# A two-layer graph network on eight cores: column sums moved to VectorE, stationary operands made in steps, row pieces asked for by SyncE

## Chip, cores and metric

The kernel runs on the 8 cores of one Trainium2 chip. The cores share nothing: each computes 512 of the 4096 output rows, from its own rotated copy of the inputs, and each has five engines that run their own instruction streams: TensorE (PE; its weight loads are shown as PEld), VectorE (DVE), ScalarE (ACT), GpSimd (POOL) and SyncE (SP), which only asks for transfers. The metric is the device time of the slowest core, in microseconds (us), as the median of several runs.

## What is computed

```
# x: (4096, 256), adj: (4096, 4096), about 0.1% off-diagonal entries, positive diagonal
deg  = adj.sum(1); dinv = (deg + 1) ** -0.5
x1   = layernorm(x + relu(dinv[:, None] * (adj + I) * dinv[None, :] @ x @ weight))
a, b = adj @ x1, adj @ x1                                     # layer 2, both types share adj
gates = sigmoid(concat([a, x1]) @ Wa.T + ba), sigmoid(concat([b, x1]) @ Wb.T + bb)
h    = x1 @ W_sa
e    = where(adj != 0, exp(-leaky_relu(s_left[:, None] + s_right[None, :])), 0)
x_a  = (e / (e.sum(1) + 1e-5)) @ h;   x_b = adj @ (x1 @ W_gcnb) + b_gcnb
out  = layernorm(x1 + sigmoid(gates[0] * x_a + gates[1] * x_b))
```

## The kernel before

**Layout.** adj is cut into 8 chunks of 512 destination rows (index `i`) and 32 tiles of 128 source rows. Each core computes layer 1 for all nodes, since layer 2 needs all of x1, and layer 2 for its own 512 rows. Everything is float32; a product is made of three TensorE products of rounded parts: high x high, high x low, low x high.

**Units and phases.** The work is a list `UNITS`. A unit of kind L is a block of adj^T: one chunk by two source tiles (128x1024 values, 512 KB), multiplied with the scaled features of these tiles. L units run in seven phases (`PHASES`): 0 to 5 take four source tiles each and phase 6 the last eight, and each phase runs over all 8 chunks, two units per chunk. ScalarE makes the high part of a block (`high`, L1017, into part_hi), VectorE the low part (`low`, L708, into part_lo), TensorE does 12 matmuls of 512 columns (`unit`, L555), and after a chunk VectorE adds the two result banks into `agg` (`keep`, L720 and L722). There are six buffers for raw blocks (`raw`), and six for the parts. A unit of kind Y multiplies x with the first weight for four later tiles (`y_batch`, L628), from transposed features (`load_xt`). Phase 6 also runs the rest of layer 1 and layer 2 behind its products (units A and E).

**Stationary operands.** The scaled features `dinv * y` of a phase's tiles are the stationary operands `sta_hi` (ScalarE, `stationary_high`, L1024) and `sta_lo` (VectorE, `stationary_low`, L752). For them the degrees of these tiles must be known. They come in two parts. The right part, columns from the phase's first tile on, is read again from HBM as 128-row pieces of up to 1024 columns (`row_pieces`, 64 in all, four buffers) and summed by ScalarE (`row_sum`, L1002). The left part is summed from blocks that pass anyway: GpSimd adds them element by element into `deg_left` (`left_sum`, L1149), or TensorE sums them with ones (`chunk_sum`, for chunk k+1 in phases 0 and 1); TensorE then sums over partitions (`left_degrees`, L589 and L592). VectorE adds both (`degrees`, L742 and L745), GpSimd takes the power -0.5 (`roots`, L1158). `AHEAD = 3` sets how many units before the end of a phase `degrees` for the next phase stands; TensorE waits at the beginning of a phase until all its low tiles are made.

**The start.** Phase 0 needs the whole column sums of the first four tiles. The 16 pairs of tiles of chunk 0 (`START_SUMS`, 512 KB each) are loaded first, 24 to 31 and 0 to 3 into the raw buffers and the rest into memory that is free until later ("stays"), and are also the blocks of the units of chunk 0 in later phases. Ten pairs are summed on TensorE with eight one-column matmuls each (`start_degrees`, L604), six are added up by VectorE (`start_add`, L824) and then summed by eight more (L613).

**Order of the work.** Every engine's stream is written out by hand in the order of `UNITS`; semaphores make an engine wait. Within one engine nothing passes a wait. `load_block` on SyncE waits until the six-buffer place is free: low part made (`lo_ready`), and for summed blocks also `sums_done` of GpSimd. Row pieces were asked for by ScalarE in a second hardware queue (L985), each when the piece four before it has been summed.

## Time and profile before

| | |
|---|---|
| median of 3 runs | 590.83 us (590.31 to 591.84) |
| the profiled execution | 589.55 us |
| its span on the slowest core (core 1) | 587.4 us |
| spans of the others | 577.1 to 584.8 us |
| busy on core 1: PE, DVE, ACT, POOL | 537.9, 435.2, 310.5, 258.2 us |
| moved by DMA on core 1 | 119.14 MB, 203 GB/s over the span |

The times below count from the first instruction of the core's span. A profile line gives the source line, the engine, the operation, what is written from what, and how often; "idle before" is the time in which the engine did nothing ahead of it, with what ended that. The chain of waits is followed back from the last instruction to what released each step; "issue" there is time for which the profile shows no wait. PEclk is the granted clock of TensorE as a share of 2.4 GHz: 0.5 is the lower level, 1.2 GHz.

### The profile page before, as it was taken

The numbers are of one execution on the slowest core, as the hardware profiler recorded it, in microseconds if no ns is written. First come the engines' busy times: TensorE is split into PE (matmuls) and PEld (weight loads), VectorE is DVE, ScalarE is ACT, GpSimd is POOL, SyncE is SP. The second block draws the span as 40 slices with busy tenths as digits, with TensorE's granted clock in tenths as the row PEclk, the third lists the DMA queues.
The fourth block names the chain that finished last, engine by engine and source line by source line (L and its number), as shares of the span: only waits on it lengthen the run. The fifth ranks groups of instructions, "written<-read, shape, count | busy, mean of one in ns | idle before, by whom it ended". The sixth has DMA issues, their size and how long they took to land.

```text
span 587.4 us, 6969 instructions; the slowest of 8 cores (577.1 to 587.4 us)
## 1 busy us (share of the span) xinstructions
PE 537.9 (92%) x2482; PEld 451.1 (77%) x2482; DVE 435.2 (74%) x577; ACT 310.5 (53%) x425; POOL 258.2 (44%) x197
## 2 busy tenths in 40 slices
PE   2997896999999999997999999999989999989794
PEld 2996685788878878886887888788778777867683
DVE  2612556888699689699668846758999998898835
ACT  2101756636685575373347536446585395857501
POOL 0103262799899689557409201035330716417001
PEclk9655897999999999998999999999999999999798
DMA  8992999879889688784967827595252372420000
GB/s 212 348 306 45 277 303 306 286 231 337 276 250 308 242 269 249 253 259 130 311 201 233 275 79 274 191 355 200 73 214 97 127 270 73 144 72 1 1 0 36
DMA packets 31106, 119.14 MB, mean 203 GB/s; under 512 B 4064, under 2 KB 5088, under 8 KB 27488
## 3 DMA queue, kind: packets, MB, share of 16 engines
q1 hardware_dynamic: 21856, 88.29, 43.7%
q10 hardware_dynamic: 9216, 30.41, 17.7%
q8 instruction: 19, 0.31, 0.2%
q14 instruction: 15, 0.12, 0.1%
HBM read 118.17 MB, written 0.52 MB: 202 GB/s over the span
## 4 chain that ended last, share of the span: by engine, by line
PE 57%; issue 17%; DMA 7%; POOL 7%; DVE 5%; ACT 3%; POOLq 1%; SPq 1%; DVEq 1%; ACTq 0%
PE bank_a L555 26%; PE bank_l L555 25%; DMA pieces<-in_rows 5%; POOL deg_left L1166 5%; PE bank_e L628 3%; DVE part_lo L708 2%; DMA raw<-in_blocks 2%; DVE agg L722 1%; PE bank_e L555 1%; SPq L467 1%; ACT pieces L1059 1%; PE bank_t L589 1%; POOL rstd L1180 1%; POOL deg_left L1172 1%; DVEq L772 1%
## 5 line engine op out<-in xcount | busy, mean ns | idle before, releaser
L708 DVE TENSOR_TENSOR part_lo<-raw,part_hi 128x1024 fp32r<-128x1024 f32 (+1 forms) x110 | 175.6, 1619 | 49.3 <-ACT part_hi L1017 48.7
L1017 ACT ACTIVATE part_hi<-raw 128x1024 fp32r<-128x1024 f32 (+1 forms) x110 | 134.4, 1241 | 82.9 <-POOL raw L1136 26.9
L1149 POOL TENSOR_TENSOR deg_left<-deg_left,raw 128x512 f32<-128x512 f32 x88 | 148.0, 1682 | 21.3 <-DMA raw<-in_blocks 8.8
L555 PE MATMUL bank_l<-part_hi,sta_hi 128*128 128x512 f32 x288 | 115.8, 403 | 15.7 <-issue 8.0
L555 PE MATMUL bank_l<-part_hi,sta_lo 128*128 128x512 f32 x288 | 113.7, 395 | 3.3 <-DVE sta_lo L752 3.3
L555 PE MATMUL bank_a<-part_hi,sta_hi 128*128 128x512 f32 x272 | 107.9, 397 | 8.0 <-DVE part_lo L708 8.0
L555 PE MATMUL bank_l<-part_lo,sta_hi 128*128 128x512 f32 x288 | 113.6, 395 | 0.0
L555 PE MATMUL bank_a<-part_lo,sta_hi 128*128 128x512 f32 x272 | 107.0, 393 | 0.0
L555 PE MATMUL bank_a<-part_hi,sta_lo 128*128 128x512 f32 x272 | 106.8, 393 | 0.0
L1166 POOL TENSOR_TENSOR deg_left<-deg_left,nodes 128x256 f32<-128x256 f32 x32 | 35.3, 1134 | 97.9 <-ACT deg_left L1041 97.9
L555 PEld LDWEIGHTS bank_l<-part_hi,sta_hi 128*128 128x128 f32 x288 | 54.9, 191 | 30.0 <-issue 13.8
L1002 ACT ACTIVATE pieces<-pieces 128x1024 f32<-128x1024 f32 (+1 forms) x64 | 62.0, 968 | 15.0 <-DMA pieces<-in_rows 15.0
L555 PEld LDWEIGHTS bank_a<-part_hi,sta_hi 128*128 128x128 f32 x272 | 51.7, 190 | 20.2 <-issue 6.2
L555 PEld LDWEIGHTS bank_l<-part_hi,sta_lo 128*128 128x128 f32 x288 | 54.9, 191 | 15.9 <-DVE sta_lo L752 4.1
L555 PEld LDWEIGHTS bank_l<-part_lo,sta_hi 128*128 128x128 f32 x288 | 55.2, 192 | 11.0
L1158 POOL TENSOR_TENSOR dinv<-degp,half 128x4 f32<-128x4 f32 (+1 forms) x7 | 11.4, 1630 | 113.7 <-DVE degp L745 81.9
L555 PEld LDWEIGHTS bank_a<-part_hi,sta_lo 128*128 128x128 f32 x272 | 51.8, 190 | 11.0
L555 PEld LDWEIGHTS bank_a<-part_lo,sta_hi 128*128 128x128 f32 x272 | 51.8, 190 | 10.6
L752 DVE SCALAR_TENSOR_TENSOR sta_lo<-nodes,dinv,sta_hi 128x256 fp32r<-128x256 f32 x32 | 36.3, 1196 | 11.5 <-ACT sta_hi L1024 11.5
L1136 POOL TENSOR_TENSOR raw<-raw,eye_sb 128x128 f32<-128x128 f32 x32 | 30.1, 964 | 24.2 <-DMA raw<-in_blocks 22.7
L1024 ACT ACTIVATE sta_hi<-nodes,dinv 128x256 fp32r<-128x256 f32 x32 | 13.6, 499 | 51.1 <-POOL dinv L1158 51.1
L722 DVE TENSOR_TENSOR agg<-bank_l,agg 128x512 f32<-128x512 f32 x52 | 33.7, 681 | 8.6 <-PE bank_l L555 7.9
(145 smaller groups left out, 744.8 us busy)
## 6 DMA issues: line engine op xcount, KB each, us to landing
raw<-in_blocks SPq DMA_DIRECT2D x90, 512.0 KB, 5.8
pieces<-in_rows ACTq DMA_DIRECT2D x52, 512.0 KB, 6.2
raw<-in_blocks SPq DMA_DIRECT2D x16, 1024.0 KB, 6.5
raw<-in_own SPq DMA_DIRECT2D x8, 1024.0 KB, 4.8
nodes<-in_xt SPq DMA_DIRECT2D x6, 512.0 KB, 6.2
nodes<-in_blocks SPq DMA_DIRECT2D x6, 512.0 KB, 15.5
pieces<-in_rows ACTq DMA_DIRECT2D x12, 256.0 KB, 6.0
stay<-in_blocks SPq DMA_DIRECT2D x4, 512.0 KB, 18.9
```

The lines of the kernel that those rows point to most:

```text
L555: ins = pe.matmul(banks[h][:], sta[:, s, h * P:(h + 1) * P], mov[:, cols], start=first and n == 0, stop=last and n == len(order) - 1)
L628: ins = pe.matmul(banks_of(u)[j // 2][:, (j % 2) * D:(j % 2 + 1) * D], sta[:, at], mov[:, h, :], start=h == 0 and m == 0, stop=h == H - 1 ...
L708: dve.tensor_tensor(part(part_lo, u), source(u), part(part_hi, u).bitcast(F32), ALU.subtract).then_inc(lo_ready, 1)
L722: dve.tensor_tensor(agg[:, u.i, h, :], banks[h][:], agg[:, u.i, h, :], ALU.add).then_inc(kept[h], 1)
L752: ins = dve.scalar_tensor_tensor(out=sta_lo[:, slot_of(t), :], in0=nodes[:, t, :], scalar=dinv[:, t:t + 1], in1=sta_hi[:, slot_of(t), :].b ...
L1002: act.activation(piece, piece, ACT.Copy, accum_out=deg_parts[:, st, w:w + 1]).then_inc(row_done, 1)
L1017: act.activation(part(part_hi, u), source(u), ACT.Copy).then_inc(hi_ready, 1)
L1024: ins = act.activation(sta_hi[:, slot_of(t), :], nodes[:, t, :], ACT.Copy, scale=dinv[:, t:t + 1])
L1136: ins = pool.tensor_tensor(square, square, eye_sb[:], ALU.add)
L1149: ins = pool.tensor_tensor(to, p, q, ALU.add)
L1158: pool.tensor_tensor(dinv[:, a:b], degp1[:, a:b], half[:, 0:b - a], ALU.pow).then_inc(dinv_ready, 1)
L1166: pool.tensor_tensor(val[:, r, :], val[:, r, :], nodes[:, RT * c + r, :], ALU.add).then_inc(added, 1)
```

## The change

Three things are changed together.

1. VectorE adds 13 of the 16 first pairs instead of 6; TensorE keeps pairs 2, 4 and 5. The last two pairs (14, 15) are added in halves of 512 columns into a second, smaller sum `start_rest`; TensorE sums the wide sum when 11 pairs are in it, and the rest at the end.
2. `stationary_high` is made in two halves and `stationary_low` in four quarters, which stand between the last units of a phase; `AHEAD = 3` becomes `AHEADS = [3, 4, 5, 5, 5, 5]`, per phase. In phase 0 the first unit waits for the first pair of tiles, the second unit for the other. Row pieces and Y units come correspondingly earlier, and the four products for `a_rep` move from the end of phase 3 to the seventh unit of phase 4.
3. The row pieces are asked for by SyncE, between the block loads and in the order in which ScalarE sums them.

```
-AHEAD = 3
+AHEADS = [3, 4, 5, 5, 5, 5]
+STA_HIGH = {3: (1, 1), 4: (2, 1), 5: (3, 2)}
+STA_LOW = {3: (1, 1, 1, 1), 4: (2, 1, 1, 1), 5: (3, 2, 1, 1)}
-        self.by_dve = n in (1, 3, 6, 8, 10, 12)
+        self.by_dve = n not in (2, 4, 5)
...
-            of_phase.insert(9 + 4 * m, Unit("Y", b=b))
+            of_phase.insert(8 + 3 * m, Unit("Y", b=b))
...
+            def load_row(r):
+                st, _, c0, c1 = r
+                n = ROW_INDEX[r]
+                if n >= PIECES:
+                    sp.wait_ge(row_done, n - PIECES + 1)
+                sp.dma_start(pieces[:, n % PIECES, 0:c1 - c0], rows[st * P:(st + 1) * P, c0:c1]).then_inc(row_in[n % PIECES], 16)
...
-                    if what == "unit" and step.kind in "LA" and not step.stays and not (k == 0 and step.i == 0):
+                    if what == "row":
+                        load_row(step)
+                    elif step.kind in "LA" and not step.stays and not (k == 0 and step.i == 0):
                         load_block(step)
...
+                if u.n == START[0] + 1:
+                    pe.wait_ge(sta_ready, 2)
...
-                pe.wait_ge(dve_summed, sum(s.by_dve for s in START_SUMS))
+                pe.wait_ge(dve_summed, sum(s.by_dve for s in START_SUMS) - 2)
...
+                pe.wait_ge(dve_summed, sum(s.by_dve for s in START_SUMS))
+                for r in range(RT):
+                    ins = pe.matmul((bank_l + bank_a)[r][:, 0:1], start_rest[:, r * P:(r + 1) * P], ones[:, 0:1], start=False, stop=True)
...
-            def stationary_low(k):
+            def stationary_low(k, quarter):
                 a, b = PHASES[k]
-                dve.wait_ge(stahi_ready, k + 1)
-                for t in range(a, b):
+                mine = range(a + quarter * (b - a) // 4, a + (quarter + 1) * (b - a) // 4)
+                dve.wait_ge(stahi_ready, mine[-1] // 2 + 1)
+                for t in mine:
...
+                one, two = source(s)[:, 0:CHUNK], source(s)[:, CHUNK:]
+                if s.n == len(START_SUMS) - 2:
+                    dve.tensor_tensor(start_rest, one, two, ALU.add).then_inc(dve_summed, 1)
+                else:
+                    dve.tensor_tensor(start_rest, start_rest, one, ALU.add)
+                    dve.drain()
+                    dve.tensor_tensor(start_rest, start_rest, two, ALU.add).then_inc(dve_summed, 1)
...
-                    if u.n == START[k + 1] - 1:
-                        stationary_low(k + 1)
+                    for quarter, before in enumerate(STA_LOW[AHEADS[k]]):
+                        if u.n == START[k + 1] - before:
+                            stationary_low(k + 1, quarter)
...
-                        if step.n == START[k + 1] - 1:
-                            stationary_high(k + 1)
+                        for half, before in enumerate(STA_HIGH[AHEADS[k]]):
+                            if step.n == START[k + 1] - before:
+                                stationary_high(k + 1, half)
...
-                    if u.n == START[k + 1] - AHEAD + 1:
+                    if u.n == START[k + 1] - AHEADS[k] + 1:
                         roots(k + 1)
```

On VectorE's stream at the start, before (agg is where start_sum lies; raw, nodes and stay hold the pairs; nodes<-bank is a kept Y result):

```order
L830 COPY nodes<-bank_e 128x512 x2
L824 TENSOR_TENSOR agg<-raw 128x1024
L830 COPY nodes<-bank_t 128x512 x2
L708 TENSOR_TENSOR part_lo<-raw,part_hi 128x1024 x2
L824 TENSOR_TENSOR agg<-agg,nodes 128x1024 x3
L824 TENSOR_TENSOR agg<-agg,stay 128x1024
L739 COPY degp<-bank_l 128x1 x2
L739 COPY degp<-bank_a 128x1 x2
L752 SCALAR_TENSOR_TENSOR sta_lo<-nodes,dinv,sta_hi 128x256 x4
```

and now, in the same place:

```order
L844 TENSOR_TENSOR agg<-raw 128x1024
L858 COPY nodes<-bank_e 128x512 x2
L858 COPY nodes<-bank_t 128x512 x2
L844 TENSOR_TENSOR agg<-agg,raw 128x1024
L725 TENSOR_TENSOR part_lo<-raw,part_hi 128x1024 x2
L844 TENSOR_TENSOR agg<-agg,nodes 128x1024 x6
L844 TENSOR_TENSOR agg<-agg,stay 128x1024 x2
L848 TENSOR_TENSOR agg<-stay 128x512
L850 TENSOR_TENSOR agg<-agg,stay 128x512
L852 TENSOR_TENSOR agg<-agg,stay 128x512
L756 COPY degp<-bank_l 128x1 x2
```

Five adds of pairs have become ten, with three half-width adds behind them, all ahead of the copy of the degrees.

On SyncE's queue after the transposed features, before (raw, nodes and stay from in_blocks are first the 16 pairs, then blocks):

```order
L467 DMA raw<-in_blocks 128x1024 x6
L465 DMA nodes<-in_blocks 128x1024 x6
L465 DMA stay<-in_blocks 128x1024 x4
L457 DMA raw<-in_blocks 128x1024 x20
L435 DMA nodes<-in_xt 128x1024
```

and now (pieces are the row pieces):

```order
L477 DMA raw<-in_blocks 128x1024 x6
L475 DMA nodes<-in_blocks 128x1024 x6
L475 DMA stay<-in_blocks 128x1024 x4
L436 DMA pieces<-in_rows 128x1024 x3
L467 DMA raw<-in_blocks 128x1024
L436 DMA pieces<-in_rows 128x512
L467 DMA raw<-in_blocks 128x1024
L436 DMA pieces<-in_rows 128x1024
```

Where 20 blocks stood in a row, row pieces now stand between them, and each from the fifth on waits for a sum of ScalarE.

On VectorE's stream at the end of phase 1, before:

```order
L742 TENSOR_REDUCE degp<-deg_parts 128x4
L745 TENSOR_TENSOR degp<-degp,bank_t 128x4
L708 TENSOR_TENSOR part_lo<-raw,part_hi 128x1024 x2
L752 SCALAR_TENSOR_TENSOR sta_lo<-nodes,dinv,sta_hi 128x256 x4
L722 TENSOR_TENSOR agg<-bank_l,agg 128x512 x2
L708 TENSOR_TENSOR part_lo<-nodes,part_hi 128x1024 x2
```

and now:

```order
L759 TENSOR_REDUCE degp<-deg_parts 128x4
L762 TENSOR_TENSOR degp<-degp,bank_t 128x4
L725 TENSOR_TENSOR part_lo<-raw,part_hi 128x1024
L739 TENSOR_TENSOR agg<-bank_a,agg 128x512 x2
L725 TENSOR_TENSOR part_lo<-raw,part_hi 128x1024
L770 SCALAR_TENSOR_TENSOR sta_lo<-nodes,dinv,sta_hi 128x256
L725 TENSOR_TENSOR part_lo<-raw,part_hi 128x1024
L770 SCALAR_TENSOR_TENSOR sta_lo<-nodes,dinv,sta_hi 128x256 x3
L739 TENSOR_TENSOR agg<-bank_l,agg 128x512 x2
L725 TENSOR_TENSOR part_lo<-nodes,part_hi 128x1024 x2
```

The degrees stand one unit earlier, and one of the four low tiles has moved ahead of the phase's last low half.

## Rows read from the trace of the kernel before

**Rows 1.** Chain of waits in order of time, phase 0: start us, us, what

```profile
79.69 12.67 DMA pieces<-in_rows
...
111.08 5.44 PE bank_a L555 x24
116.52 1.14 issue
```

**Rows 2.** Stretches of core 1: busy us (instructions) per engine, granted clock, DMA share, GB/s

```profile
20.00:35.00 15.00, 15.00 (x74) 15.00 (x73) 7.70 (x7) 2.12 (x2) 1.02 (x3) 0.51 1.00 323
...
60.00:80.00 20.00, 18.61 (x75) 15.28 (x76) 9.85 (x10) 14.65 (x25) 4.85 (x4) 0.88 0.97 296
```

**Rows 3.** Timeline of core 1, the start: start us, us, engine, line, operation [idle before]

```profile
28.46 1.23 DVE L824 TENSOR_TENSOR agg<-agg,nodes 128x1024 f32<-128x1024 f32 x1 [1.82 <-DMA nodes<-in_blocks]
...
31.91 1.23 DVE L824 TENSOR_TENSOR agg<-agg,stay 128x1024 f32<-128x1024 f32 x1 [2.22 <-DMA stay<-in_blocks]
...
50.78 0.99 PE L604 MATMUL bank_l<-ones_r,stay 128*128 128x1 f32 x4
51.63 0.99 PE L604 MATMUL bank_a<-ones_r,stay 128*128 128x1 f32 x4
...
55.88 5.45 DVE L752 SCALAR_TENSOR_TENSOR sta_lo<-nodes,dinv,sta_hi 128x256 fp32r<-128x256 f32 x4 [2.87 <-ACT sta_hi L1024]
...
61.38 1.22 PE L555 MATMUL bank_l<-part_hi,sta_lo 128*128 128x512 f32 x2 [3.35 <-DVE sta_lo L752]
...
67.55 0.39 PE L555 MATMUL bank_a<-part_hi,sta_hi 128*128 128x512 f32 x1
```

**Rows 4.** Chain of waits in order of time, the later boundaries

```profile
167.98 1.21 issue
...
216.84 1.26 issue
218.10 5.72 PE bank_l L555 x24
...
265.75 3.00 issue
268.76 7.33 PE bank_l L555 x24
...
371.55 1.03 issue
```

**Rows 5.** Timeline of GpSimd on core 1, phases 1 to 3

```profile
112.21 2.73 POOL L1149 TENSOR_TENSOR deg_left<-deg_left,raw 128x512 f32<-128x512 f32 x2 [0.16 <-issue]
...
157.33 1.93 POOL L1158 TENSOR_TENSOR dinv<-degp,half 128x4 f32<-128x4 f32 x1 [1.27 <-DVE degp L745]
...
206.25 1.93 POOL L1158 TENSOR_TENSOR dinv<-degp,half 128x4 f32<-128x4 f32 x1 [4.74 <-DVE degp L745]
...
255.04 1.02 POOL L1158 TENSOR_TENSOR dinv<-degp,half 128x4 f32<-128x4 f32 x1 [11.06 <-DVE degp L745]
```

**Rows 6.** Timeline of VectorE on core 1, three boundaries

```profile
161.04 5.71 DVE L752 SCALAR_TENSOR_TENSOR sta_lo<-nodes,dinv,sta_hi 128x256 fp32r<-128x256 f32 x4 [1.52 <-ACT sta_hi L1024]
...
264.53 3.00 DVE L859 TENSOR_SCALAR nodes<-ones_r,a_sb 128x128 f32<-128x128 f32 x4
...
365.83 3.25 DVE L752 SCALAR_TENSOR_TENSOR sta_lo<-nodes,dinv,sta_hi 128x256 fp32r<-128x256 f32 x8 [2.52 <-ACT sta_hi L1024]
```

**Rows 7.** The page's groups: line, engine, operation xcount | busy us, mean ns | idle before

```profile
L708 DVE TENSOR_TENSOR part_lo<-raw,part_hi 128x1024 fp32r<-128x1024 f32 (+1 forms) x110 | 175.6, 1619 | 49.3 <-ACT part_hi L1017 48.7
L1017 ACT ACTIVATE part_hi<-raw 128x1024 fp32r<-128x1024 f32 (+1 forms) x110 | 134.4, 1241 | 82.9 <-POOL raw L1136 26.9
...
L1002 ACT ACTIVATE pieces<-pieces 128x1024 f32<-128x1024 f32 (+1 forms) x64 | 62.0, 968 | 15.0 <-DMA pieces<-in_rows 15.0
```

**Rows 8.** The page's DMA issues: what, queue, xcount, KB each, us to landing

```profile
raw<-in_blocks SPq DMA_DIRECT2D x90, 512.0 KB, 5.8
...
stay<-in_blocks SPq DMA_DIRECT2D x4, 512.0 KB, 18.9
```

More of the change, by code:

```diff
@@ L242, in phase_steps @@
     start = ROWS_AFTER if k == 0 else 0
-    room = len(units) - AHEAD - start
+    room = len(units) - (AHEADS[k] if k < LAST else 0) - start
     for j, u in enumerate(units):
@@ L675, in _ @@
                         score_setup()
-                    if j == len(units) - AHEAD - 2 and PHASES[k + 1][0] >= FIRST_SUMMED * RT:
+                    if j == len(units) - AHEADS[k] - 2 and PHASES[k + 1][0] >= FIRST_SUMMED * RT:
                         left_degrees(k + 1)
-            pe.wait_ge(sta_ready, LAST + 1)
+            pe.wait_ge(sta_ready, TILES // 2)
             for q, u in enumerate(UNITS[START[LAST]:]):
@@ L736, in degrees @@
                 if k == 0:
-                    dve.wait_ge(pe_summed, sum(not s.by_dve for s in START_SUMS))
+                    dve.wait_ge(pe_summed, sum(not s.by_dve for s in START_SUMS) + 1)
                     for r in range(RT):
@@ L823, in start_add @@
                 dve.drain()
-                dve.tensor_tensor(start_sum, source(first) if s.done == 2 else start_sum, source(s), ALU.add).then_inc(dve_summed, 1 + (s.done == 2))
+                if s.n < len(START_SUMS) - 2:
+                    dve.tensor_tensor(start_sum, source(first) if s.done == 2 else start_sum, source(s), ALU.add).then_inc(dve_summed, 1 + (s.done == 2))
+                    return
+                one, two = source(s)[:, 0:CHUNK], source(s)[:, CHUNK:]
[5 more added lines that the diff above has]
+                    dve.tensor_tensor(start_rest, start_rest, two, ALU.add).then_inc(dve_summed, 1)
             def keep_early(u):
@@ L836, in _ @@
             start_add(mine[0], mine[0])
+            start_add(mine[1], mine[0])
             keep_early(UNITS[0])
[L838 removed]
             keep_early(UNITS[1])
+            start_add(mine[2], mine[0])
             low(UNITS[START[0]])
             low(UNITS[START[0] + 1])
[L842 removed]
+            for s in mine[3:]:
                 start_add(s, mine[0])
             degrees(0)
[L845 removed]
+            for quarter in range(4):
+                stationary_low(0, quarter)
             for k in range(LAST):
@@ L980, in _ @@
         def _(act):
-            def load_row(n):
-                st, _, c0, c1 = ROWS[n]
-                if n >= PIECES:
-                    act.wait_ge(row_done, n - PIECES + 1)
-                act.dma_start(pieces[:, n % PIECES, 0:c1 - c0], rows[st * P:(st + 1) * P, c0:c1]).then_inc(row_in[n % PIECES], 16)
-            loaded = PIECES
-            def load_rows(upto):
-                nonlocal loaded
-                for n in range(loaded, min(upto, len(ROWS))):
-                    load_row(n)
-                loaded = max(loaded, upto)
             def row_sum(r):
@@ L1017, in high, with stationary_high @@
                 act.activation(part(part_hi, u), source(u), ACT.Copy).then_inc(hi_ready, 1)
-            def stationary_high(k):
+            def stationary_high(k, half):
                 a, b = PHASES[k]
-                act.wait_ge(dinv_ready, k + 1)
-                act.wait_ge(y_kept, sum(batch[0] <= k for batch in BATCHES))
-                for t in range(a, b):
+                mine = range(a + half * (b - a) // 2, a + (half + 1) * (b - a) // 2)
+                if half == 0:
+                    act.wait_ge(dinv_ready, k + 1)
+                act.wait_ge(y_kept, sum(batch[1] <= mine[-1] for batch in BATCHES))
+                for t in mine:
                     ins = act.activation(sta_hi[:, slot_of(t), :], nodes[:, t, :], ACT.Copy, scale=dinv[:, t:t + 1])
-                ins.then_inc(stahi_ready, 1)
+                    if t % 2:
+                        ins.then_inc(stahi_ready, 1)
             def keep_y(b):
@@ L1074, in _ @@
                 high(u)
-            stationary_high(0)
-            for n in range(PIECES):
-                load_row(n)
-            after = 0
+            stationary_high(0, 0)
+            stationary_high(0, 1)
             def keep_chunk_row(k):
```

34 lines of the change are left out of this document (15 added, 19 removed).

## The prediction

> **What bounds the kernel now.** I read the page's chain of waits first, then the same chain in order of time, then stretches and engines where it stops being TensorE, all on core 1, the slowest. Half of the chain is TensorE's dense products at one unit (a chunk by two source tiles) in 2.72 us: 24 matmuls, two units, in 5.44 [rows 1]. From the second phase on TensorE waits for almost nothing; the time to win lies in three places.
>
> *The start.* From 17.5 to 52.62 us (51.63 + 0.99) TensorE makes degree column sums, at the half clock: the granted clock is 0.51 in 20 to 35 us, that is the 1.2 GHz level [rows 2, 3]. A group of four recorded instructions takes 0.85 us (50.78 to 51.63), and a pair of tiles four such groups, 3.4 us, while pairs land every 1.72 us (28.46 to 31.91 is two pairs) [rows 3]. So the sums are late by TensorE's rate, not by the loads. The chain that follows (degrees, root, high and low stationary parts) ends in a wait of 3.35 us for the low part, and unit 2 begins only at 67.55 [rows 3].
>
> *Phase 0.* From 55 us on row pieces are summed by ScalarE as they come. The DMA engines are 97% busy at 296 GB/s, 305 if full [rows 2]; in the chain a row piece keeps ScalarE, and everything behind it there, for up to 12.67 us, and the phase ends at 116.52 with a gap of 1.14 [rows 1].
>
> *The boundaries.* Gaps of 1.21, 1.26, 3.00 and 1.03 us; after the 3.00 the first 24 matmuls take 7.33 instead of 5.72, the cost of a fallen clock [rows 4]. What ends last at each is VectorE: four low tiles at once, then a kept result, then the low half of the next phase's first block. GpSimd is near its limit too: it sums blocks for the left degrees without a pause from 112.21 and was free only 1.27 us before the root at 157.33 and 4.74 us before the one at 206.25, but 11.06 before that at 255.04 [rows 5].
>
> **The change part by part.**
>
> *Degree sums.* VectorE takes 13 of 16 pairs. One add of a pair costs 1.23 us, less than the 1.72 between landings [rows 3], so it keeps up and the last landing decides. The pair at 31.91 is the 13th; three more land by 31.91 + 3 x 1.72 = 37.1. The last pair is folded in halves, two adds of about 0.65 (half of 1.23) with drains: 38.5. TensorE then has four matmuls, two groups of 0.85: 40.3; its eight on the wide sum (3.4 us) run before that. End of the sums 52.62 to 40.3: **-12.3**. VectorE was idle there, and GpSimd has only four diagonal adds, so nothing else pays.
>
> *Stationary in steps, phase 0.* TensorE no longer waits for four low tiles; the first unit needs one pair, the second unit the other. The wait of 3.35 goes, and up to 0.9 more as the first high pair is enough: unit 2 begins at 67.55 - 12.3 - 3.35 - 0.6 = **51.3**. The low tiles get cheaper: four took 5.45 with GpSimd summing beside them [rows 3], but eight took 3.25 with GpSimd idle [rows 6], 0.41 each, and in the new order of the queue no block that GpSimd sums is asked for before a row piece has been summed.
>
> *SyncE's queue.* All 64 row issues leave ScalarE's queue (its issues overlapped its work, so nothing is won there) and stand between the block loads. First three row pieces and a block follow the start's pairs; the fifth piece waits until ScalarE has summed the first, at about 45 us, when the six transfers ahead of it have just landed. So the transfers hardly pause. Left to move for phase 0 are 14 blocks of 512 KB, 12 pieces of 512 and 4 of 256: 14.7 MB, at 305 GB/s 48.2 us, the last at 37.1 + 48.2 = 85.3. The last three blocks land 1.72 apart but are used 2.72 apart, each after 1.24 on ScalarE and 1.62 on VectorE [rows 7]: 85.3 - 3.4 + 2.9 + 3 x 2.72 = 93.0. TensorE alone could not be done before 51.3 + 14 x 2.72 = 89.4, so both limits are near. This first boundary keeps its three units of lead and all four low tiles at the last unit, so the gap of 1.14 stays: phase 1 begins at **94.1** instead of 117.66 (-23.5). Behind a row wait in the queue now stand the block loads of the following units and the transposed node loads; they are asked for about four units ahead, 11 us of TensorE, against a landing of 5.8 when little is queued [rows 8], so I cost that at nothing; without the cover it is the rival below.
>
> *Phases 1 and 2: GpSimd.* Its work is the same, but it starts later against TensorE: the first block it sums in phase 1 comes seven transfers after 85.3, at 97.4 (before, it was there early, and GpSimd began 112.21 - 117.66, 5 us ahead of the phase; now 3 us behind). From there to the readiness for the third phase's root took 206.25 - 4.74 - 112.21 = 89.3 us [rows 5]; again so, that root ends at 97.4 + 89.3 + 1.9 = 188.6. From a root's end to the next phase's first matmul was 169.19 - 159.26 = 9.9 us [rows 4, 5]; spreading the low tiles takes some off, but two low halves now stand between them; 9.9 to 11.4, I take 10.9: phase 3 begins at 199.5, against 218.10: **-18.6**. By TensorE alone it would be 94.1 + (51.5 - 1.2) + (48.9 - 1.3) = 192.0. If GpSimd's adds, 2.73 for two where VectorE is idle [rows 5], went at that pace, it would not be late at all; that is the other end. I take 89.3, because VectorE is as busy as it was.
>
> On that sharing of time there is a row and a rule. Four low tiles took 5.71 us beside GpSimd's sums, 1.43 each, against 0.41 without [rows 6]. The Trainium skill (SBUF — State Buffer, "Who interferes with whom") says that a VectorE instruction with two inputs in SBUF and a GpSimd one that reads SBUF exclude each other, the second waiting for the whole of the first; it speaks against moving low tiles into GpSimd's busy stretch. By it a low tile would cost 0.41 plus one add of 1.37, 1.78; four of them 1.4 us more at each of two boundaries, and the forecast 2.8 us later; by the row nothing. The row is nearer.
>
> *Later boundaries.* From phase 3 on GpSimd has 11 us to spare [rows 5]. The lead of five units and the spread low tiles take the 3.00, and with it the 1.61 of fallen clock, and the 1.03 [rows 4]. The 3.00 is also the four a_rep products on VectorE [rows 6], which move into phase 4, where GpSimd is done and VectorE gains on TensorE; if that cover is missing they cost up to 3.0 again. Leaving 0.3: **-5.3**. The last phase keeps its chain.
>
> Sum: -18.6 - 5.3 = -23.9, from the profiled execution's 589.55: 565.6. The median of the runs is 1.3 above that execution, and I split the difference downwards a little for GpSimd's lower end: **565**.
>
> **The rivals.**
>
> *GpSimd keeps up.* Speaks for it: TensorE's and VectorE's gaps leave it free ports; against: 1.27 us of slack before a change that takes 8 us of lead. Phase 3 then begins at 192.0, -26.1 - 5.3 = -31.4: 558.
>
> *The start is not shortened,* because the loads end later than I put them or VectorE misses its landings. Without the 12.3 the fifth row piece is asked for at 57, the queue idles some 10 us from 46 on, and phase 0 ends 10 us later than above: 575. Against it: 1.23 under 1.72.
>
> *One queue in lockstep.* The piece n + 4 is asked for only when n has been summed. If asking to landing took the 12.67 of [rows 1] and the sum 0.97 [rows 7], four pieces take 13.6 us; they belong to 3.25 units, 8.8 us of TensorE: 4.8 us lost per four. Phases 0 and 1 have 28 pieces, seven such rounds, 34 us: 599, slower than before. It decides from a landing of 7.8 us (8.8 - 0.97). For it: loads queued behind ten others took 18.9 us [rows 8]. Against it: they were long because the engines were full, and full engines are what the 305 GB/s already counts. The Trainium skill (DMA: Bandwidth & Descriptors, "Two DMAs through the same engine are not ordered") says that descriptors of one queue start in order; the 18.9 agrees. By that rule a row piece starts after all blocks asked for before it; a queue that interleaved would let it pass, and the rival would fall.
>
> **How the numbers follow.** GpSimd sets phases 1 and 2: 0.45, 565. It keeps up: 0.27, 558. Start or phase 0 gives back about ten: 0.20, 575. Lockstep: 0.05, 599. The rest, 0.03, lies between, near no change (a measurement here tells about 0.3% from none). The range goes from 554 (558 less 2.7, which 14.7 MB would save at the 323 GB/s of 20 to 35 us [rows 2], and 1 for the start's low parts) to 579 (575 plus 4, for GpSimd's 11.4 and the two a_rep microseconds). Faster by over 0.3% 0.93, within 0.02, slower 0.05.
>
> **What would show it.** Column sums that end at 40 to 41 us; unit 2 at 50 to 52; phase 1's first matmul at 93 to 96 with the DMA engines full from 37 to 85; GpSimd without idle time before the second and third root, and TensorE gaps of 2 to 5 us at these two boundaries and hardly any later. No gap at the second and third boundary means that GpSimd kept up; ScalarE waiting 8 us or more at each fourth row piece means lockstep. The forecast is wrong if loads run well under 300 GB/s with one queue, or if a unit's low half waits behind the quarters.

## The result, and the profile after

The changed kernel takes 571.8 to 574.6 us where the kernel before took 590.3 to 591.8: the ratio is 0.9702, with a 95% interval of 0.9673 to 0.9732. That is some 17 us won; the forecast was 25 won and 565. (Two further runs of it, of 592 and 604 us, had one die at a lower clock and are left out.) The profiled execution took 574.63 us with a span of 572.8 on its slowest core, 7.

First the start, which went as forecast. TensorE, VectorE and SyncE on core 7, the timeline (start us, us, engine, line, what, in brackets the idle time before and what ended it; it answers to [rows 3]):

```profile
33.49 2.54 DVE L844 TENSOR_TENSOR agg<-agg,stay 128x1024 f32<-128x1024 f32 x2
36.09 1.01 PE L627 MATMUL bank_l<-ones_r,agg 128*128 128x1 f32 x4 [9.31 <-DVE agg L844]
36.12 0.69 DVE L848 TENSOR_TENSOR agg<-stay 128x512 f32<-128x512 f32 x1
...
37.67 0.69 DVE L852 TENSOR_TENSOR agg<-agg,stay 128x512 f32<-128x512 f32 x1
...
40.37 0.99 PE L631 MATMUL bank_a<-ones_r,agg 128*128 128x1 f32 x4
...
43.83 1.68 DVE L770 SCALAR_TENSOR_TENSOR sta_lo<-nodes,dinv,sta_hi 128x256 fp32r<-128x256 f32 x4 [2.07 <-ACT sta_hi L1041]
43.94 1.19 PE L569 MATMUL bank_l<-part_hi,sta_hi 128*128 128x512 f32 x2 [2.57 <-ACT sta_hi L1041]
45.65 0.33 SPq L436 DMA_DIRECT2D pieces<-in_rows  x1
...
52.06 0.39 PE L569 MATMUL bank_a<-part_hi,sta_hi 128*128 128x512 f32 x1
```

The column sums end at 41.4 instead of 52.62, four low tiles take 1.68 us, and unit 2 begins at 52.06 instead of 67.55. The fifth row piece is asked for at 45.65, and then comes the first thing that was not forecast. Core 7 by stretches of 2 us (busy time of each engine; the last three columns are the granted clock, the DMA share and GB/s; answers to [rows 2]):

```profile
42.00:44.00 2.00, 0.07 (x1) 0.10 (x1) 0.17 (x1) 1.11 (x3) 0.85 (x1) 0.50 0.69 269
44.00:46.00 2.00, 2.00 (x5) 1.61 (x6) 1.50 (x4) 2.00 (x5) 0.00 (x0) 0.50 0.03 10
46.00:48.00 2.00, 2.00 (x6) 1.52 (x6) 0.00 (x0) 2.00 (x5) 0.00 (x0) 0.50 0.10 12
48.00:50.00 2.00, 2.00 (x7) 1.60 (x6) 1.23 (x1) 2.00 (x4) 0.00 (x0) 0.64 0.92 174
```

For four microseconds the DMA engines stand at 0.03 and 0.10: SyncE waits for a row buffer, and the blocks that could be fetched meanwhile stand behind that wait. The phases then begin as follows (first matmul of phases 1, 2 and 3 in TensorE's timeline of core 7):

```profile
100.91 0.47 PE L569 MATMUL bank_l<-part_hi,sta_hi 128*128 128x512 f32 x1 [1.96 <-DVE part_lo L725]
...
155.99 0.77 PE L569 MATMUL bank_l<-part_hi,sta_hi 128*128 128x512 f32 x1 [3.67 <-DVE part_lo L725]
...
209.84 0.73 PE L569 MATMUL bank_l<-part_hi,sta_hi 128*128 128x512 f32 x1 [2.25 <-DVE part_lo L725]
```

Forecast were 94.1 for phase 1 and 199.5 for phase 3; they are 100.91 and 209.84. What happened between unit 2 and phase 1 is one more row of the stretches of core 7 (PE, PEld, DVE, ACT and POOL busy, then the same three columns):

```profile
52.06:100.91 48.85, 43.53 (x186) 34.77 (x184) 29.88 (x34) 32.78 (x49) 31.44 (x20) 0.97 0.97 312
```

TensorE was at work for 43.5 of these 48.85 us and waited for 5.3. GpSimd's timeline of core 7 shows its limit, answering to [rows 5]: both roots now follow work of its own without idle time, but in between it stands still for blocks.

```profile
110.70 3.14 POOL L1163 TENSOR_TENSOR deg_left<-deg_left,raw 128x512 f32<-128x512 f32 x2 [1.95 <-DMA raw<-in_blocks]
...
124.23 3.53 POOL L1163 TENSOR_TENSOR deg_left<-deg_left,raw 128x512 f32<-128x512 f32 x2 [3.00 <-DMA raw<-in_blocks]
...
141.16 1.02 POOL L1172 TENSOR_TENSOR dinv<-degp,half 128x4 f32<-128x4 f32 x1 [0.16 <-issue]
...
166.50 3.63 POOL L1163 TENSOR_TENSOR deg_left<-deg_left,raw 128x512 f32<-128x512 f32 x2 [4.93 <-DMA raw<-in_blocks]
...
193.69 1.02 POOL L1172 TENSOR_TENSOR dinv<-degp,half 128x4 f32<-128x4 f32 x1 [0.16 <-issue]
```

What SyncE waited for on core 7 between 95 and 200 us (what, who ended it: us in total, times, longest). L436 asks for a row piece, L445 for the transposed nodes, L457 and L467 for a block:

```profile
SPq L436 <- ACT pieces L1017: 40.4, 10, 10.3
SPq L467 <- DVE part_lo L725: 13.4, 10, 3.0
SPq L457 <- POOL deg_left L1163: 20.9, 8, 3.7
SPq L445 <- DVE part_lo L725: 8.6, 2, 5.1
```

A wait at L457 or L467 is the block's own: its buffer is in use. 49 us of waits are not the blocks' own (40.4 + 8.6), and blocks stand behind them. From issue to landing the page gives 8.8 us for a block instead of 5.8, and 9.4 for a row piece (answers to [rows 8]):

```profile
raw<-in_blocks SPq DMA_DIRECT2D x90, 512.0 KB, 8.8
pieces<-in_rows SPq DMA_DIRECT2D x52, 512.0 KB, 9.4
```

The later boundaries went as forecast: phases 3 to 5 take 149.4 us on core 7 (first matmul of phase 6 at 359.21 less 209.84) where they took 154.5 (372.58 - 218.10, [rows 4]), 5.1 less.

### The profile page after: what moved, and what is told of

The parts are those of the page before. It is cut to its first block, busy times and chain, and to the rows that moved or that the text cites. A ratio compares the mean times of both kernels' runs of the same rounds, so it can differ in the third digit from the quotient of the medians.

```text
span 572.8 us, 6778 instructions; the slowest of 8 cores (562.4 to 572.8 us)
## 1 busy us (share of the span) xinstructions
PE 520.2 (91%) x2378; PEld 432.2 (75%) x2378; DVE 434.7 (76%) x585; ACT 312.4 (55%) x425; POOL 251.3 (44%) x197
## 4 chain that ended last, share of the span: by engine, by line
PE 42%; POOLq 18%; issue 18%; DVE 8%; POOL 7%; DMA 2%; ACT 2%; SPq 1%; DVEq 1%; ACTq 0%
PE bank_l L569 19%; PE bank_a L569 17%; POOLq L1167 10%; POOLq L1165 7%; POOL deg_left L1180 3%; DVE part_lo L725 3%; DMA raw<-in_blocks 2%; PE bank_e L646 2%; PE bank_e L569 2%; DVE agg L844 2%; DVE agg L739 1%; DVE sta_lo L770 1%; SPq L477 1%; POOL rstd L1194 1%; PE bank_t L663 1%
## 5 line engine op out<-in xcount | busy, mean ns | idle before, releaser
L725 DVE TENSOR_TENSOR part_lo<-raw,part_hi 128x1024 fp32r<-128x1024 f32 (+1 forms) x110 | 180.6, 1656 | 49.5 <-ACT part_hi L1032 48.9
L1163 POOL TENSOR_TENSOR deg_left<-deg_left,raw 128x512 f32<-128x512 f32 x88 | 151.5, 1722 | 44.8 <-DMA raw<-in_blocks 34.4
L569 PE MATMUL bank_l<-part_hi,sta_hi 128*128 128x512 f32 x288 | 117.0, 407 | 13.6 <-DVE part_lo L725 11.1
L569 PE MATMUL bank_l<-part_lo,sta_hi 128*128 128x512 f32 x288 | 115.6, 402 | 0.0
L569 PE MATMUL bank_l<-part_hi,sta_lo 128*128 128x512 f32 x288 | 114.9, 400 | 0.0
L1180 POOL TENSOR_TENSOR deg_left<-deg_left,nodes 128x256 f32<-128x256 f32 x32 | 31.8, 1023 | 106.7 <-ACT deg_left L1059 106.7
L1017 ACT ACTIVATE pieces<-pieces 128x1024 f32<-128x1024 f32 (+1 forms) x64 | 62.0, 969 | 14.5 <-DMA pieces<-in_rows 14.5
L569 PEld LDWEIGHTS bank_l<-part_hi,sta_lo 128*128 128x128 f32 x288 | 56.2, 195 | 12.3
L739 DVE TENSOR_TENSOR agg<-bank_l,agg 128x512 f32<-128x512 f32 x52 | 34.0, 682 | 11.6 <-PE bank_l L569 11.1
L739 DVE TENSOR_TENSOR agg<-bank_a,agg 128x512 f32<-128x512 f32 x42 | 28.3, 686 | 15.6 <-PE bank_a L569 15.5
L1150 POOL TENSOR_TENSOR raw<-raw,eye_sb 128x128 f32<-128x128 f32 x32 | 23.9, 768 | 32.9 <-DMA raw<-in_blocks 31.8
L569 PE MATMUL bank_e<-part_hi,sta_hi 128*128 128x512 f32 x80 | 32.6, 407 | 2.1 <-DVE part_lo L725 2.1
```

Of the source, the lines that this page charges most:

```text
L569: ins = pe.matmul(banks[h][:], sta[:, s, h * P:(h + 1) * P], mov[:, cols], start=first and n == 0, stop=last and n == len(order) - 1)
L725: dve.tensor_tensor(part(part_lo, u), source(u), part(part_hi, u).bitcast(F32), ALU.subtract).then_inc(lo_ready, 1)
L739: dve.tensor_tensor(agg[:, u.i, h, :], banks[h][:], agg[:, u.i, h, :], ALU.add).then_inc(kept[h], 1)
L1017: act.activation(piece, piece, ACT.Copy, accum_out=deg_parts[:, st, w:w + 1]).then_inc(row_done, 1)
L1150: ins = pool.tensor_tensor(square, square, eye_sb[:], ALU.add)
L1163: ins = pool.tensor_tensor(to, p, q, ALU.add)
```

## The experiments

Theory: GpSimd's adds set phases 1 and 2, and SyncE's in-order queue starves them. Rivals: the adds would keep up and only loads are late; the gain is the start's alone; the leads and steps carry it. The columns of the table: time (median; for the changed kernel the range) and ratio, with its interval, to the kernel before on the same chip, whose median there was 590.9 to 593.2; first matmul of phases 1, 3 and 6, each the mean of the eight cores, read from each core's timeline; and GpSimd's idle time for blocks (deg_left released by a DMA) in 95 to 200 us on the slowest core.

| run | us | ratio (95%) | phase 1 | phase 3 | phase 6 | idle |
|---|---|---|---|---|---|---|
| before | 590.8 | 1 | 112.3 | 213.8 | 367.6 | 0 |
| changed kernel | 571.8 to 574.6 | 0.9702 (0.9673 to 0.9732) | 97.8 | 204.6 | 353.0 | 13.7 |
| c1_sums | 579.1 | 0.9791 (0.9766 to 0.9817) | 100.7 | 204.0 | 358.9 | 2.1 |
| c2_rows_act | 580.1 | 0.9808 (0.9775 to 0.9840) | 99.9 | 209.7 | 359.2 | 16.5 |
| c3_lead3 | 571.8 | 0.9670 (0.9644 to 0.9695) | 97.7 | 203.2 | 351.1 | 16.3 |
| c4_quarter | 562.3 | 0.9496 (0.9463 to 0.9530) | 98.1 | 197.1 | 344.7 | 54.1 |
| d1_xt8 | 572.1 | 0.9661 (0.9632 to 0.9690) | 98.4 | 204.0 | 352.9 | 14.7 |
| d3_hoist2_xt8 | 567.8 | 0.9591 (0.9563 to 0.9618) | 98.9 | 201.6 | 349.9 | 1.7 |
| f1_rep_back | 578.6 | 0.9775 (0.9743 to 0.9807) | 99.9 | 207.1 | 358.7 | 19.0 |
| f2_best | 568.1 | 0.9587 (0.9555 to 0.9620) | 99.5 | 200.2 | 348.0 | 0.7 |
| g1_sums_rep | 578.1 | 0.9762 (0.9731 to 0.9793) | 104.2 | 207.7 | 357.6 | 2.2 |
| g2_act_xt8 | 573.6 | 0.9680 (0.9653 to 0.9706) | 101.0 | 203.8 | 352.9 | 1.4 |
| g3_hoist_quarter | 562.1 | 0.9486 (0.9458 to 0.9513) | 98.1 | 195.7 | 343.3 | 37.3 |
| d2_hoist2 | 577.4 | 0.9752 (0.9715 to 0.9790) | 99.1 | 207.9 | 356.6 | 17.1 |

### One part alone, or undone

**c1_sums**: the kernel before with the sums of the change.

```diff
-        self.by_dve = n in (1, 3, 6, 8, 10, 12)
+        self.by_dve = n not in (2, 4, 5)
...
```

The rest of its diff is the second sum `start_rest` and the order of the adds, as in the change.

> The kernel before with one part of the change alone: VectorE sums 13 of the 16 first pairs; stationary operands, leads and the asking for row pieces stay as before. Theory (the sums only shift the start, and everything behind them, the loads of phase 0 and the sums on GpSimd too, shifts along): column sums end near 41 instead of 52.6 us, phase 1 begins near 106 instead of 117.7, phase 3 near 206 instead of 218, and the time is 578 to 580 against 591. Rival (phase 0 is held by its 14.7 MB, asked for late by ScalarE, so that an earlier start only meets later transfers): column sums end at 41 too, but phase 1 begins at 112 or later and the time is 585 or more.

Measured: 579.1 us, as the theory had it. On the mean of the cores phase 1 begins 11.6 us earlier (112.3 to 100.7) and phase 3 9.8 earlier; on the latest core, whose times the expectation gave, at 105.2 and 205.7. GpSimd hardly waits for loads. The shift of the start is passed on nearly whole; it is some 12 of the 17 us.

**c2_rows_act**: the changed kernel, row pieces asked for by ScalarE.

```diff
...
-                    if what == "row":
-                        load_row(step)
-                    elif step.kind in "LA" and not step.stays and not (k == 0 and step.i == 0):
+                    if what == "unit" and step.kind in "LA" and not step.stays and not (k == 0 and step.i == 0):
...
```

> The changed kernel with one part undone: ScalarE asks for the row pieces again, in its own queue; VectorE's sums, the steps and the leads stay. Theory (SyncE's one queue wins some 5 us in phase 0, but block loads and the transposed nodes wait in it behind row pieces, which starves GpSimd in phases 1 and 2 and gives the 5 us back by phase 3): phase 1 begins at 104 to 106 instead of 100.9, GpSimd idles under 3 us in the two phases instead of 10, phase 3 begins at 206 to 210 (209.8 with SyncE's queue), and the time is 571 to 576, within 0.4% of the changed kernel's 574. Rival (the queue's gain in phase 0 lasts): the time is 579 to 584.

Measured: 580.1 us, the rival's number, by another mechanism than either. Phase 1 begins only 2 us later than with SyncE's queue (99.9 against 97.8), but GpSimd waits 16.5 us for blocks on the slowest core, although no row piece stands in SyncE's queue. Its two long waits there, GpSimd on core 4:

```profile
115.17 2.73 POOL L1176 TENSOR_TENSOR deg_left<-deg_left,raw 128x512 f32<-128x512 f32 x2 [10.53 <-DMA raw<-in_blocks]
170.36 2.74 POOL L1176 TENSOR_TENSOR deg_left<-deg_left,raw 128x512 f32<-128x512 f32 x2 [5.98 <-DMA raw<-in_blocks]
```

and SyncE of that core in 100 to 210 us:

```profile
SPq L450 <- POOL deg_left L1176: 48.5, 14, 5.9
SPq L438 <- DVE part_lo L716: 25.8, 2, 13.8
SPq L460 <- DVE part_lo L716: 23.0, 16, 3.7
```

L438 asks for the transposed nodes and waits for VectorE's low half of a staying unit, 25.8 us in two waits. The change asks for them ahead of a phase's unit 6, before it was unit 8 (`XT_AT`, a number that is not among the three parts of the change above and to which the prediction gave no cost). The length of the wait alone does not decide: SyncE waited at that request in the kernel before too, here core 1 in 95 to 200 us, with no idle time of GpSimd for blocks.

```profile
SPq L435 <- DVE part_lo L708: 18.8, 2, 11.5
```

**c3_lead3**: the lead of three at every boundary.

```diff
-AHEADS = [3, 4, 5, 5, 5, 5]
+AHEADS = [3, 3, 3, 3, 3, 3]
```

> The changed kernel with the lead set back to three units at every boundary, so that degrees, both high halves and all low quarters come at the phase's last units as before; phase 0's steps, VectorE's sums, SyncE's queue and the moved a_rep products stay. Theory (the longer lead takes the later boundaries' gaps): phases 3 to 5 take 152 to 154 us instead of 149.5, and phases 1 and 2 lose 1 to 2 as well; 577 to 580 against 574. Rival (the gap of 3.0 and its cold clock came from the a_rep products alone, and the lead is worth nothing): 574 to 575.

Measured: 571.8 us, no slower than the changed kernel and, if anything, 2 us faster (the intervals overlap). Phases 3 to 5 take 147.9 against 148.4 on the mean. No gain of the longer lead shows.

**f1_rep_back**: the four a_rep products made at the end of phase 3 again.

```diff
-                    if u.n == START[SETUP] + 6:
+                if k == SETUP - 1:
                         dve.wait_ge(consts_in, 16 * len(consts))
```

> The changed kernel with one move undone: VectorE makes the four a_rep products at the end of phase 3 again, ahead of phase 4's first low half, not six units into phase 4. Theory (at the later boundaries the whole gain is that move; the lead of five units and the low parts in quarters give nothing, since the run with the lead of three kept it): phase 4 begins 3 to 5 us later, phases 3 to 5 take 152 to 153.5 us on the mean of the cores instead of 148.4, and the time is 577 to 579. Rival (the spread low parts and the longer lead hide the products too): 574 to 575.

Measured: 578.6 us, 4 to 5 slower; phases 3 to 5 take 151.6 on the mean instead of 148.4. On the slowest core, 3, the chain in order of time (start us, us, what) shows the old gap and its cold start, 2.71 and 7.32 where the next 24 matmuls take 5.44:

```profile
252.00 5.44 PE bank_a L569 x24
257.44 2.71 issue
260.14 7.32 PE bank_l L569 x24
267.47 5.44 PE bank_a L569 x24
```

In the changed kernel the chain runs on there without a gap. The 2.71 and the 1.88 (7.32 - 5.44) make 4.6 at this boundary: there the gain is the moved products, neither the lead nor the quarters. That the time rose by about as much is in part chance: phases 3 to 5 as a whole are 3.2 us longer on the mean, and phase 3 began 2.5 later (207.1 against 204.6), where the two kernels run the same instructions.

**g1_sums_rep**: the two small edits alone on the kernel before, the diff of c1 and the products moved:

```diff
-                if k == SETUP - 1:
+                    if u.n == START[SETUP] + 6:
                         dve.wait_ge(consts_in, 16 * len(consts))
```

> The kernel before with two parts of the change alone: VectorE's sums of 13 pairs, and the four a_rep products six units into phase 4. Lead of three, low parts at once, transposed nodes at unit 8 and row pieces asked for by ScalarE stay as before. Theory (these two small edits are the whole gain; steps, leads and the one queue add up to nothing): 4 us less than the sums alone (579.1), 574 to 576, the changed kernel's own time. Rival (without the stepped low parts and the leads the later boundaries keep gaps): 577 to 579.

Measured: 578.1 us, a miss: 1 us less than the sums alone, not 4. Phases 3 to 5 do take 149.9 us on the mean instead of 154.9, so the products' 5 us are won there; but this execution came to phase 1 3.5 later (104.2 against 100.7), where the two kernels run the same instructions. Against g2_act_xt8 below (573.6, on the same chip), which has the steps and leads as well, 4.5 us are missing, and no run of the one comes near the other. So the steps and the order of the remaining units are worth something, but where it comes from stays open: the two profiles differ by 3.2 us at the start of phase 1 already, less than the 3.5 between two executions of the same instructions.

### The queue

**d1_xt8**: the changed kernel with one number set back.

```diff
-XT_AT = 6
+XT_AT = 8
```

> The changed kernel with one number set back: SyncE asks for the transposed nodes ahead of unit 8 of a phase instead of unit 6, as before the change. Theory (at unit 6 that request waits in SyncE's queue for VectorE's low half of the phase's second staying unit, and the block loads behind it come late and starve GpSimd): GpSimd's idle time for blocks in phases 1 and 2 falls from some 10 us to under 5, phases 1 and 2 together take 103 to 104 us on the mean of the cores instead of 106.8 (103.3 with VectorE's sums alone), and the time is 570 to 572 against the changed kernel's 574. Rival (the wait ends before the blocks behind it are needed; the row pieces' waits are what holds them): 574 to 575.

Measured: 572.1 us, and phases 1 and 2 take 105.6 instead of 106.8. The time is close to the theory's, but 571.8 to 572.4 lies within the scatter of the changed kernel's runs (571.8 to 574.6), and the mechanism did not show: GpSimd still idles 14.7 us, and 41.4 us of row waits remain in SyncE's queue.

**g2_act_xt8**: the same diff (`XT_AT` from 6 to 8) on c2_rows_act.

> The changed kernel with ScalarE asking for the row pieces again, as in the run that gave 580.1, and the transposed nodes at unit 8. Theory (in that run the blocks waited in SyncE's queue behind the transposed nodes alone, which kept GpSimd idle for 16.5 us in phases 1 and 2 on the slowest core): GpSimd's idle time for blocks in 95 to 200 us falls under 3 us, phases 1 and 2 take 103 to 104.5 us on the mean of the cores instead of 109.8, and the time is 573 to 576. Rival (something else of the change, the leads or the low quarters, lengthens these phases): 578 or more.

Measured: 573.6 us, idle 1.4, phases 1 and 2 102.8. With ScalarE asking for the row pieces, the place of the transposed nodes alone is worth 6.5 us (7.6 by the ratios). And with that request at unit 8, ScalarE's asking and SyncE's (572.1 in d1_xt8) differ by less than their intervals: by itself the one queue wins nothing that shows.

**d3_hoist2_xt8**: SyncE's queue kept, `XT_AT = 8`, and each row piece asked for two units later in the order:

```diff
...
+        if what == "row":
+            held.append((seen + 2, step))
+            continue
+        result.append((what, step))
+        seen += 1
+        while held and held[0][0] <= seen:
+            result.append(("row", held.pop(0)[1]))
...
-                for n, (what, step) in enumerate(phase_steps(k)):
+                for n, (what, step) in enumerate(load_steps(k)):
```

> The same (transposed nodes at unit 8), and in SyncE's queue each row piece is asked for two units later in the order, so that the blocks of the next two units stand ahead of it and no longer wait behind a row buffer. Theory (the row waits empty the queue at 44 to 48 us and hold up blocks later): the DMA engines are busy over 0.8 in 42 to 48 us on the slowest core, phase 1 begins at 93 to 95 us on the mean of the cores instead of 97.8, and the time is 565 to 568, 4 us below the run with unit 8 alone. Rival (phase 0 is limited by its bytes, and a piece asked for later is landed later, so ScalarE waits longer for it and what the blocks win the pieces lose): phase 1 begins at 97 or later and the time is that of the run with unit 8 alone, or more.

Measured: 567.8 us, faster than both kernels. The pause is gone, here core 2 by stretches (columns as above):

```profile
42.00:44.00 2.00, 0.98 (x2) 0.83 (x3) 1.09 (x3) 2.00 (x5) 0.00 (x0) 0.50 0.94 289
44.00:46.00 2.00, 2.00 (x6) 1.59 (x5) 0.59 (x2) 2.00 (x5) 0.00 (x0) 0.50 0.96 188
46.00:48.00 2.00, 2.00 (x6) 1.51 (x6) 0.23 (x1) 2.00 (x4) 1.29 (x1) 0.50 0.97 346
```

Yet phase 1 begins at 98.9 on the mean, not at 93 to 95. That is the rival's number, but its reason, the bytes, does not show: on core 2 the last of phase 0's 14 blocks is asked for at 75.59 and lands 10.2 us later, at 85.8, and phase 1 begins only at 99.47. From unit 2 on TensorE is at work for 43.4 us of that time and waits for 4.9:

```profile
51.18:99.47 48.29, 43.39 (x186) 34.70 (x184) 32.41 (x35) 32.62 (x51) 30.00 (x20) 0.96 0.99 303
```

What is won lies in phases 1 and 2, 102.7 us instead of 106.8. SyncE's waits and GpSimd's on that core in 95 to 200 us (L451 asks for a row piece, L460 for the transposed nodes):

```profile
SPq L482 <- DVE part_lo L740: 36.0, 21, 4.7
SPq L472 <- POOL deg_left L1178: 16.6, 7, 6.0
SPq L451 <- ACT pieces L1032: 14.3, 9, 5.1
SPq L460 <- DVE part_lo L740: 9.7, 2, 5.2
```

```profile
POOL dinv L1187 <- DVE degp L777: 2.8, 1, 2.8
POOL deg_left L1178 <- DMA raw<-in_blocks: 1.7, 3, 0.8
```

The waits that are not the blocks' own fall from 49.0 to 24.0, and GpSimd's idle time for blocks from 13.7 to 1.7. The cores also come together: phase 3 begins between 200.3 and 202.8 on the eight, where it was 200.4 to 209.8. The earliest core won nothing, the latest 7.0, about what the time fell by.

**d2_hoist2**: the diff of d3 without the line of `XT_AT`, which stays at 6.

> The changed kernel with the row pieces two units later in SyncE's queue, and the transposed nodes left at unit 6. Theory (the two waits in one in-order queue hide each other; with the row pieces out of the way the wait of the transposed nodes holds up the blocks by itself, as it did with ScalarE asking for the pieces): GpSimd idles 8 us or more for blocks in 95 to 200 us, and the time is 571 to 573. Rival (the place of the transposed nodes is worth nothing, since it moved the changed kernel by 2 us at most): 567 to 569.

Measured: 577.4 us, slower than the changed kernel. GpSimd idles 17.1 us, as expected; the loss is more than expected, perhaps because row pieces now stand behind that request too: ScalarE waits 32.4 us for them, where it is 9.5 in d3_hoist2_xt8. That wait and SyncE's at the transposed nodes, core 4, in 95 to 200 us:

```profile
ACT pieces L1032 <- DMA pieces<-in_rows: 32.4, 12, 11.2
...
SPq L460 <- DVE part_lo L740: 24.6, 2, 13.1
```

So the place of that one request is worth some 2 us in the changed kernel, where row waits stand around it (no more than the scatter of its runs), 6.5 with the pieces in ScalarE's queue, and 9.6 with the pieces asked for later.

**f2_best**: the diffs of d3 and of c3 together.

> The changed kernel with all three together: transposed nodes at unit 8, row pieces two units later in SyncE's queue, and the lead of three units at every boundary. Theory (GpSimd's adds set phases 1 and 2, and all three take waits out of its way): the three gains add up to some 9 us, 563 to 566, below both kernels. Rival (GpSimd's adds alone take the time that is left, and the three overlap): 569 to 572, no better than the lead of three alone (571.8).

Measured: 568.1, the same as d3 and just below the rival's 569 to 572. The three gains do not add up: with the loads in time, a lead of three is no better than the longer one.

### GpSimd's adds

**c4_quarter** and, on top of d3, **g3_hoist_quarter**: from phase 1 on 128 of 512 columns are added.

```diff
-                first = max(0, PHASES[u.k][1] - RT * u.i) * P
+                first = max(max(0, PHASES[u.k][1] - RT * u.i) * P, CHUNK - P if u.k else 0)
                 to = deg_left[:, u.i - FIRST_SUMMED, first:]
```

> The changed kernel, but from phase 1 on GpSimd adds only the last 128 of each tile's 512 columns to the left degrees, so the degrees of later phases are not the reference's; loads, waits and all other work stay. Theory (GpSimd's adds set phases 1 and 2): phase 3 begins 6 to 10 us earlier, at 200 to 204 instead of 209.8, and the time is 564 to 568. Rival (the loads that wait in SyncE's queue set them, GpSimd would have kept up): phase 3 begins at 207 or later and the time is 571 or more.

> The fastest version so far (transposed nodes at unit 8, row pieces two units later in SyncE's queue, 567.8), but from phase 1 on GpSimd adds only the last 128 of each tile's 512 columns to the left degrees, so the degrees of later phases are not the reference's. Theory (with the loads no longer late, GpSimd's adds are what is left above TensorE in phases 1 and 2): the two phases take 98 to 100 us on the mean of the cores instead of 102.7, and the time is 563 to 565. Rival (bytes or VectorE set them there, and the quarter adds win nothing): 567 or more.

Measured: 562.3 and 562.1, both more gain than the theory gave. Phases 1 and 2 take 99.0 and 97.6 us on the mean, where they take 106.8 and 102.7 with full adds. With short adds GpSimd idles 54.1 us for blocks in c4_quarter, and the time is none the worse for it: late loads cost only as long as GpSimd has no time to spare. The two times agree, so with a quarter of its adds the order in the queue is worth nothing. The groups of 100 to 205 us, forms kept apart, say where the time goes; of the changed kernel, core 7 (xcount | busy us, mean ns | idle before):

```profile
L1163 POOL TENSOR_TENSOR deg_left<-deg_left,raw 128x512 f32<-128x512 f32 x46 | 81.4, 1770 | 19.0 <-DMA raw<-in_blocks 13.7 <-issue 2.1
...
L725 DVE TENSOR_TENSOR part_lo<-raw,part_hi 128x1024 fp32r<-128x1024 f32 x28 | 44.4, 1602 | 17.0 <-ACT part_hi L1032 17.0
L770 DVE SCALAR_TENSOR_TENSOR sta_lo<-nodes,dinv,sta_hi 128x256 fp32r<-128x256 f32 x7 | 10.4, 1512 | 0.0
```

and of c4_quarter, core 5:

```profile
L1163 POOL TENSOR_TENSOR deg_left<-deg_left,raw 128x128 f32<-128x128 f32 x50 | 31.5, 630 | 63.9 <-DMA raw<-in_blocks 60.2 <-issue 0.2
...
L725 DVE TENSOR_TENSOR part_lo<-raw,part_hi 128x1024 fp32r<-128x1024 f32 x31 | 38.3, 1250 | 16.2 <-ACT part_hi L1032 16.1
...
L770 DVE SCALAR_TENSOR_TENSOR sta_lo<-nodes,dinv,sta_hi 128x256 fp32r<-128x256 f32 x8 | 4.5, 589 | 0.0
```

Not only GpSimd's own adds shrink: a unit's low half goes from 1602 to 1250 ns, a low tile from 1512 to 589. How much of the 12 us is GpSimd's queue and how much VectorE made faster, these two runs can't tell apart.

## Why the prediction was right or wrong

The direction, the bound on GpSimd and the start held, and the time fell into the range. Two steps failed: phase 0 was given too little work on TensorE, and SyncE's queue was costed at nothing.

**Degree sums, -12.3.** Held: they end at 41.4 on core 7 (forecast 40.3), 11.3 us sooner, and the run with them alone gained 12. That the last landing decides was not quite so: VectorE's adds run back to back from 25.59 to 38.4, and its rate and the landings end together, as early as forecast (38.5). The missing 1.1 us are TensorE's: its eight matmuls on the wide sum were to run before that, but they begin only at 36.09, and the four on the rest follow them at 39.5.

**Stationary in steps, phase 0.** Held: unit 2 at 52.06 against 51.3, low tiles of 0.42.

**Phase 0's end, "TensorE alone could not be done before 51.3 + 14 x 2.72 = 89.4".** This step failed: phase 1 began 6.8 us late (100.91 against 94.1). The loads were to end it, and TensorE's own time was put at 38.1; it took 43.5. Of the 5.4 between, 2.8 are products that the sum leaves out (sums with ones for the next chunk and sums over partitions), most of the rest is two units of 7.33 us instead of 5.44 at a fallen clock (0.74 granted in 68 to 72 us, after a wait of 2.02). Unit 2 came 0.8 later, and the waits are 5.3 us where the forecast had 4.7: together 6.8. "So the transfers hardly pause" failed too, as the queue stood for some 4 us and the last of the 14 blocks landed at 89.7 instead of 85.3. But that is not what made phase 1 late: in d3_hoist2_xt8 the pause is gone and phase 1 begins no earlier.

**SyncE's queue, "I cost that at nothing".** This step failed in phases 1 and 2. The cover of four units was not there: the buffer of a row piece comes free only when the piece four before it has been summed, so blocks behind that wait are asked for hardly earlier than the piece, and the transposed nodes, moved from unit 8 to unit 6, add their own wait (8.6 us here, 25.8 where ScalarE asks for the pieces). With SyncE's 49 us of such waits GpSimd stood idle for 13.7 us. With both mended (d3) the two phases take 4.1 us less on the mean, the last core comes to phase 3 7.0 sooner, and the kernel takes 567.8, 2.8 above the forecast. The rival named lockstep, at 599, had the place right, and its condition by the letter: pieces landed after 9.4 us in the median, above its 7.8. Its sign did not show: ScalarE waited 14.5 us for all 64 pieces, as before (15.0), and never over 2.2. And its price was wrong: the waits overlap with other work and became time mainly through GpSimd.

**Phases 1 and 2, GpSimd.** The mechanism was right: both roots follow GpSimd's own work, TensorE waits 3.67 and 2.25 us at these boundaries, and with short adds 12 us go. The size was near by luck: 89.3 us from the first summed block to the third phase's root were 93.7 (100.0 to 193.7), but 13.7 of these are the waits for blocks, and GpSimd's own work in them is 76.7 us where it was 81.7. Phase 3 came 10.3 late, 6.8 from phase 0 and 3.5 here. The rival that GpSimd keeps up falls.

One reading behind it was wrong. Two adds in 2.73 us are not the pace "where VectorE is idle": at 112.21 [rows 5] VectorE was making low tiles, on core 1 of the kernel before. It is also the pace with VectorE idle (in the changed kernel at 127.92, VectorE idle from 126.6 to 130.8). So low tiles do not slow GpSimd's adds; low halves do, as VectorE makes two from 167.88 on:

```profile
109.53 5.70 DVE L752 SCALAR_TENSOR_TENSOR sta_lo<-nodes,dinv,sta_hi 128x256 fp32r<-128x256 f32 x4 [1.52 <-ACT sta_hi L1024]
167.88 3.44 DVE L708 TENSOR_TENSOR part_lo<-nodes,part_hi 128x1024 fp32r<-128x1024 f32 x2
168.07 4.41 POOL L1149 TENSOR_TENSOR deg_left<-deg_left,raw 128x512 f32<-128x512 f32 x2 [0.16 <-issue]
```

On the sharing of time: low tiles in these phases took 1.51 us (seven at 1512 ns), between the 1.43 of [rows 6] and the 1.78 worked out by the rule of the Trainium skill (SBUF — State Buffer, "Who interferes with whom"), nearer to the row. That GpSimd's adds hold low tiles up is shown, by 589 ns beside short adds.

**Later boundaries, -5.3.** Right in size (5.1 on core 7), but the reasons were mixed up: the products' move alone gives 5.0 on the mean (g1_sums_rep against c1_sums), and for the lead of five no run shows anything.

In sum, against a forecast span of 563.4 (565.6 less the 2.15 around it): +10.3 at phase 3, +0.2 in phases 3 to 5, -1.2 in the last phase (213.6 us instead of 214.8), which with rounding is the profiled span of 572.8. The time lies next to the rival of 575, "start or phase 0 gives back about ten". Its condition did not come, as the start was shortened; phase 0 gave back 6.8, by work that it does not name, and the rest comes from phases 1 and 2. That its number was met is luck.

## What to carry to other kernels

When loads of two kinds go into one in-order queue, cost each request by when its own buffer comes free: what stands behind it can be asked for no earlier, and a wait of 10 us that shows on SyncE alone can become idle time of whoever needs the next block. Ask first for what the bounding engine needs, and put the request that waits longest last. The same number was worth some 2 us (no more than the scatter of the runs), 6.5 or 9.6 here, depending on the other waits in the queue, so an edit that measures as nothing may only be hidden. And when loads are to set the end of a phase, add up every product of the other engine in it before calling it the lesser limit.

## What was not expected of the hardware

The DMA engines moved more than the 305 GB/s of the estimate: on core 7, in 65 to 80 us, 338 to 343 GB/s at a share of 0.98 to 1.00, from one queue. And the eight cores ran the same program apart: phase 3 began 9.4 us earlier on the first core than on the last in the changed kernel, 2.6 in d3_hoist2_xt8. What spreads them stays open: it was 9.2 in the kernel before and 8.9 in g1_sums_rep, where GpSimd hardly waits for blocks, so waits in the queue are not shown to be the cause.
